# Where the first quantised-weight unit and the transposed padding mask are loaded, and where VectorE waits for the mask

**Profiler page.** The page is one execution under the profiler, slowest core; times in us unless marked ns, Lnnn a source line. Parts: engine busy times, 40 slices in busy tenths (PEclk is TensorE's granted clock), DMA queues, the critical chain, the costliest instruction groups (busy, mean ns, idle before and its releaser), DMA issues. The chain is left out here.

```text
span 1464.1 us, 29786 instructions
## 1 busy us (share of the span) xinstructions
PE 1292.1 (88%) x8832; PEld 949.8 (65%) x8847; DVE 1042.8 (71%) x2336; ACT 920.9 (63%) x3577; POOL 754.2 (52%) x1068
## 2 busy tenths in 40 slices
PE   3899999999963899999999999999999994359991
PEld 2234444444432688888888888888888883349991
DVE  6466666666544888888888888888888877835554
ACT  1245454554534988888888888888888863313230
POOL 2355464645432566666666666666655542723331
PEclk8799999999985999999999999999999996569996
DMA  6443333323002311011110111101120005422225
GB/s 128 110 78 54 71 57 65 68 54 70 15 1 79 113 37 37 0 36 36 36 36 0 36 36 36 36 0 36 38 70 1 2 1 176 138 77 80 90 73 172
DMA packets 134339, 83.50 MB, mean 57 GB/s; under 512 B 67309, under 2 KB 129774, under 8 KB 134256
## 3 DMA queue, kind: packets, MB, share of 16 engines
q1 hardware_dynamic: 125280, 72.50, 19.4%
q0 software_dynamic: 3744, 8.43, 1.6%
q10 hardware_dynamic: 5232, 1.54, 0.5%
HBM read 50.01 MB, written 34.00 MB: 57 GB/s over the span
## 5 line engine op out<-in xcount | busy, mean ns | idle before, releaser
L1358 POOL TENSOR_TENSOR head_rstd<-head_rstd,minus_half 128x4 f32<-128x4 f32 x192 | 240.8, 1254 | 15.0
L1348 ACT ACTIVATE squares<-ps 128x128 bf16<-128x128 f32 x768 | 202.1, 282 | 49.9 <-PE ps L1320 39.7
L1320 PE MATMUL ps<-l_wb,xq 128*128 128x512 f16 (+1 forms) x1024 | 211.3, 329 | 6.7 <-DVE xq L1282 4.6
L1428 POOL TENSOR_TENSOR prob<-prob,rinv 128x512 f32<-128x512 f32 x128 | 135.5, 1058 | 118.0 <-DVE rinv L1423 116.5
L1415 ACT ACTIVATE prob<-ps,nmax 128x128 f32<-128x128 f32 x512 | 182.7, 384 | 11.4 <-DVE nmax L1408 11.4
L1378 ACT ACTIVATE headsT<-ps,l_hln 128x256 f32<-128x256 f32 (+1 forms) x256 | 166.6, 678 | 25.6 <-PE ps L1371 25.6
L1348 ACT ACTIVATION_READ_ACCUMULATOR squares<-ps 128x1 f32 x768 | 163.5, 214 | 0.0
L1364 DVE TENSOR_TENSOR heads_n<-ps,head_rstd 128x512 f32<-128x512 f32 x192 | 131.5, 685 | 38.8 <-POOL head_rstd L1358 38.8
L656 DVE TENSOR_REDUCE nmax<-ps 128x4 f32<-128x512 f32 x128 | 85.1, 682 | 75.4 <-PE ps L649 75.2
L1320 PEld LDWEIGHTS ps<-l_wb,xq 128*128 (+1 forms) x1024 | 101.0, 99 | 53.6 <-DVE xq L1282 5.0
L1401 PE MATMUL ps<-headsT 128*128 128x128 f32 x1024 | 135.2, 275 | 0.3 <-issue 0.3
(11 more groups left out here) (303 smaller groups left out, 2762.6 us busy)
## 6 DMA issues: line engine op xcount, KB each, us to landing
slots<-blank_slot SPq DMA_DIRECT2D x16, 1161.0 KB, 5.6
taken<-slots SPq DMA_DIRECT2D x23, 258.0 KB, 2.8
w_out_raw<-in_wprojT SPq DMA_DIRECT2D x8, 512.0 KB, 4.4
raw<-in_winT SPq DMA_DIRECT2D x4, 1024.0 KB, 9.2
raw<-in_woutT SPq DMA_DIRECT2D x4, 1024.0 KB, 6.1
back<-picked SPq DMA_DIRECT2D x8, 512.0 KB, 7.2
q_stack<-q_parts SPq DMA_DIRECT2D x48, 64.0 KB
k_blocks<-k_parts SPq DMA_DIRECT2D x192, 16.0 KB
```

The source lines that it names most:

```text
L1320: last = e.matmul(out, xq[:, k, which, slot_at], weights(k, hl, c0, n), start=(k == 0 and hl == 0), stop=(k == KD - 1 and hl == 1))
L1348: last = e.activation(squares[:, 4 * n + h, :], A[n][:, h * HD1:(h + 1) * HD1], ACT.Square, scale=HD1**-0.5, accum_out=hss[:, 4 * n + h:4 ...
L1358: e.tensor_tensor(hr[:, four], hr[:, four], t["half"][:, four], ALU.pow).then_inc(g_r[n].sem, 1)
L1428: e.tensor_tensor(prob[:, kind, :, :], prob[:, kind, :, :], spread(rinv[:, kind, :], P), ALU.mult).then_inc(g_p[kind].sem, 1)
```

**Timings so far.**

- time, median of 3: 1465.79 us (1464.54 to 1466.74)
- profiled execution: its time: 1465.79 us
- profiled execution: its span: 1464.1 us
- mean granted TensorE clock: 0.935
- busy share: PE 88%, DVE 71%, ACT 63%, POOL 52%

**Task.**

```python
x = x + tanh(g_xattn[0]) * L0_xattn(_layernorm(x), ctx, causal_mask, padding_mask, Wq, bq, Wk, bk, Wv, bv, Wo, bo)
x = x + tanh(g_ffn[0])   * L0_ffn(_layernorm(x), w_up, w_down)
x = x + tanh(g_xattn[1]) * L1_xattn(_layernorm(x), ctx, ...)   # its q, k, v weights: the "units"
x = x + tanh(g_ffn[1])   * L1_ffn(_layernorm(x), Wr, Win, Wout)

def L0_xattn(X, enc, ...):                 # 32 heads of 8, in 8 groups
    q, k, v = X @ Wq.T + bq, enc @ Wk.T + bk, enc @ Wv.T + bv
    scores = where(causal | padding, -inf, q . k / sqrt(8))
    return softmax(scores) @ v @ Wo.T + bo
```

**Patch.** The transposed padding mask `padT8` is no longer loaded from ScalarE's queue in the piece "weights" but from SyncE's, behind the bulk of x. SyncE's first unit load LW 0 moves from behind the first context load to behind INT 0, and the bulk of x ("rest") stands ahead of it; "weights" is now tied to the second context load and stays where it was. `list.insert` gets its position before the pop, so LW 0 comes out directly behind INT 0. On VectorE the piece "gated" (the wait for `padT8` and for the gates, then `pad_key` and `gbo`) moves from ahead of the fifth maximum of row 0 to ahead of WM 0.

```diff
     @s.piece("rest", "sync")
     def _(e):
         load_rows(e, 2)
+        e.dma_start(padT8[:, :], a["padding"].rearrange("b t -> t b"), allow_slow_non_contiguous=True).then_inc(pad_in, 16)
...
         e.dma_start(had2[:, :], a["had128"]).then_inc(late, 16)
-        e.dma_start(padT8[:, :], a["padding"].rearrange("b t -> t b"), allow_slow_non_contiguous=True).then_inc(pad_in, 16)
...
-            ("sync", "LW", 0, 0): ("weights",), ("sync", "INS", 0, 0): ("blocks",), ("sync", "CT", 2, 0): ("rest",),
+            ("sync", "CT", 1, 1): ("weights",), ("sync", "INS", 0, 0): ("blocks",), ("sync", "LW", 0, 0): ("rest",),
...
-            ("vector", "P1", 1, 1): ("ready",), ("vector", "WM", 0, 0): ("masks", "late"), ("vector", "MX", 0, 0, 4): ("gated",), ("vector", "P1", 4, 0): ("rows",),
+            ("vector", "P1", 1, 1): ("ready",), ("vector", "WM", 0, 0): ("masks", "late", "gated"), ("vector", "P1", 4, 0): ("rows",),
         }
         steps = some(owner, -B, last)
         if owner == "sync":
-            steps.insert(1, steps.pop(steps.index(("LW", 0, 0))))
+            steps.insert(steps.index(("INT", 0, 0)), steps.pop(steps.index(("LW", 0, 0))))
```

**Forecast.** No engine was taken as the limit at the start, only transfers and each engine's program order. The first maximum 11.6 us late, less 3 to 4 us given back, made +8 us: 1474 us, range 1468 to 1481.

**After the run.** Run time went up by 0.57%.

| | before | after |
|---|---|---|
| time, median | 1465.67 us (1464.54 to 1466.74, 4 runs) | 1473.96 us (1473.31 to 1474.89, 4 runs) |
| ratio after/before | | 1.0057, 95% interval 1.004 to 1.0075 |
| span of the profiled execution | 1464.1 us | 1472.8 us |
| first maximum of row 0 | 34.12 us | 44.89 us |
| first scores of the second row | 50.35 us | 59.05 us |

A forecast was written before the change was run, and what follows sets the result against it.

The forecast's parts named there:

- No engine is the limit at the start, and the delay reaches the end whole: First attention row: waits for transfers and program order bound it; PE, busy 39.84 of 40 us later, makes up no delay.
- Direction and time: Whole kernel: slower by 8 us, 0.5%, to 1474 us; chance of slower 0.86.
- The first copies land 1 to 2 us sooner: Start: without `unit_raw` and `padT8` beside the first inputs, first stores and copies of q and k land 1 to 2 us sooner.
- The first maximum 11.6 us late: Row 0 on VectorE: the sum over late units starts near 44 us, the first maximum near 45.7 instead of 34.12.
- the units' 512 KB take 3.4 us behind the bulk: SyncE's queue: six unit loads land 3.4 us after the rows of x, at about 150 KB per us.
- 3 to 4 us come back: Second row: with x landed, its store and copies find an emptier queue, returning 3 to 4 us of the delay.

**Why the prediction was right in its time and not in every step.**

**Main cause.** The padding mask `padT8` (2 KB) and the first unit of layer 1's weights (512 KB) are loaded behind 1536 KB of x (the bulk) instead of before row 0's work, and VectorE's fixed order has the waits for both ahead of row 0's first maximum. VectorE stood idle for 11.31 us until the mask and for 1.41 us more until the unit; the first maximum moved from 34.12 to 44.89 us, TensorE's (PE's) first scores of the second row from 50.35 to 59.05, the end of the span from 1464.1 to 1472.8. With only the mask late the kernel lost 8.0 us, with only the units late 7.5, with both 8.3: the waits overlap. With only VectorE's wait for the mask moved and both loads early it lost nothing (ratio 1.0003, 0.9993 to 1.0013).

**No engine is the limit at the start, and the delay reaches the end whole: right.** PE is busy 39.84 of the 40 us from 80 us on in both kernels, and the 8.7 us between the second row's scores are 8.7 us at the first output projection and 8.7 us at the end.

**Direction and time: right.** 1474 us were forecast, 1473.96 measured.

**The first copies land 1 to 2 us sooner: right for the sum, small for the copies.** The bulk of x was issued at 29.79 instead of 31.71 us, 1.9 sooner, which is the term that the sum used. Row 0's scores, which wait for the copies, started at 29.76 instead of 33.04 us, 3.3 sooner; in the five other kernels with one or both of the loads late they started at 29.49 to 31.34. It gained nothing, as PE then waited 13.98 us for VectorE.

**The first maximum 11.6 us late: 10.8 measured, but one term was right only by its sum.** The prediction had the units' 512 KB take 3.4 us behind the bulk, at the rate of 150 KB per us. With the mask loaded early and only the units late, the last unit was there 11.2 us after the bulk was issued (30.10 to 41.34), and the bulk's own landing took 9.6 us of it: the units cost about 1.6 us, not 3.4. In the changed kernel it took 13.7 us (29.79 to 43.47), of which the bulk's landing took 10.3 and what followed 3.4. So the mask behind the bulk, to which the sum gave no time, adds about 2.4 us (13.68 less 11.24; with row 0's maxima taken ahead of the waits, 13.6 with the mask late and 11.5 with it early): it is 2 KB, but 2064 packets, and the issue behind it held SyncE for 7.06 us. That units and mask together came to the 3.4 us put down for the units alone was luck. The rate was not the bulk's own either: issued later, behind mask and units, the same bulk landed in 7.0 us, 219 KB per us. Its 10.2 us probably hold time behind row 0's copies, which no run isolated.

The Trainium skill, "DMA: Bandwidth & Descriptors", "Rules for kernel authors", says that a strided last dimension lowers to one descriptor per element. The traces agree, with about one packet for each byte of the mask: moving its 2048 bytes from ScalarE's queue to SyncE's moved 2064 packets (5232 to 3168 on one, 125280 to 127344 on the other).

**3 to 4 us come back: 2.1 did, and in only one of the two places named.** The prediction expected the second row's store of q and k parts and its copies back both to find an emptier queue with x landed. The copies did not gain: from their issue to the scores took 7.43 us before and 7.87 after. What came back lay in the store. Before, it went out 3.53 us after the first maximum (34.12 to 37.65), held by row 0's copies, which were still landing beside the bulk; after, 1.60 us (44.89 to 46.49). The copies followed the store 0.58 us sooner. The lines of the kernel before (scores of row 0, store and copies of the second row; then SyncE's waits for such copies in the first 60 us, the shorter of the two ahead of this store: us, times, longest):

```profile
33.04 0.61 PE L648 MATMUL ps<-mask,minus 128*128 128x512 bf16 x1 [8.22 <-DMA k_blocks<-k_parts]
...
37.65 0.88 SPq L603 DMA_DIRECT2D q_parts<-q_part  x2
...
42.92 0.33 SPq L616 DMA_DIRECT2D q_stack<-q_parts  x1
```
```profile
SPq L601 <- DMA q_rows<-q_parts: 6.9, 2, 4.3
```

and of the kernel after (the issue of the second row's copies, and the landing of the bulk):

```profile
51.18 0.36 SPq L616 DMA_DIRECT2D q_stack<-q_parts  x1
```
```profile
x_rows<-in_x SPq DMA_DIRECT2D x1, 1536.0 KB, 10.3
```

Added up, the delay of the second row's scores is 10.77 - 1.93 (the store) - 0.58 (the step from it to the copies) + 0.44 (the copies) = 8.70 us. The first maximum's delay was forecast 0.8 us too large and the return 1 to 2 us too large, and the errors cancelled: that the time came out at 1474 us is in part luck.

**What the prediction did not name: SyncE's order is a second way to the same loss.** With row 0's maxima taken ahead of both waits, the first maximum came at 31.70 us, 2.4 us earlier than before the change, yet the kernel still lost 6.2 us (4.1 to 8.9 by the interval): the second row's store, ready at 33.3 us, was issued at 42.39, because SyncE was held in issuing the units behind the mask. With the mask taken off SyncE's queue as well, the store left at 36.90 and the loss was 3.5 us (2.1 to 4.8); 2.0 of it are seen in the second row's scores (52.35 us), from the second unit load, which waited 2.9 us for the first to land and has the copies behind it on SyncE.

**Open.** In every kernel of the experiments that lost time, the loss is 1.0 to 1.8 us more than the delay of the second row's scores: 8.0 against 6.9 us with only the mask late, 7.5 against 6.5 with only the units late, 4.8 against 3.7 with the bulk behind both, 6.2 against 4.5 with row 0's maxima ahead of both waits, and 3.5 against 2.0 with these and the mask early. In the full change it is 8.3 against 8.7. A likely reason, not shown, is the trace that the delays are counted from: its execution took 1465.79 us, 1.5 more than the median of the kernel before on the experiments' chips. In the kernel with only the maxima moved ahead the profiled execution was also the fastest of four, and why the others took up to 3.5 us more was not settled.

**What to carry to other kernels.**

A wait costs what stands behind it in its engine's program. Before a load is moved later, find the first instruction of every in-order engine, the issuing one too, that waits for it or stands behind its issue, and set the new landing time against the time at which that instruction ran: here the sum over the unit ran at 30.03 us, and its data now came at 43.47. And two late transfers behind one bulk transfer are nearly one delay, not two, so undoing one of them gains little. Here the losses against the kernel before are 8.3 us with both late and 8.0 and 7.5 with one, differences that lie within the intervals; in the traces, undoing one brought the second row's scores forward by 1.9 and 2.2 us of 8.7.

**What the runs showed of the hardware that was not expected.**

- The issue that followed the mask's 2064 packets, with the bulk of x ahead of them, held SyncE for 7.06 and 6.90 us (a unit load) or 6.83 us (a context load). Behind the bulk alone it was 2.19 to 3.07 us, behind the mask alone 3.19, so it takes both. In all three long cases the issue ended 0.2 to 0.8 us before the bulk had landed. With row 0's maxima ahead of VectorE's waits, taking this 2 KB transfer off SyncE's queue let the second row's store go out 5.5 us sooner (42.39 to 36.90).
- The same 1536 KB took 10.3 us to land when issued right behind row 0's copies (at 29.79 us), and 7.0 us when issued 6.7 us later, behind mask and units. What its queue still held is the likely reason; no run isolated it.
- The granted clock did not follow the idle time of PE, nor did the pace of the matmuls follow it. From 30 to 40 us it was 0.50 (1.2 GHz) in the kernel before, with PE busy 6.50 us, and 1.00 (2.4 GHz) after, with 1.65. From 50 to 60 us it was 0.50 before and 1.00 after, and 0.53 after from 60 to 70: of two slow stretches one was left. Yet row 0's first score matmuls started 0.41 to 0.43 us apart at 0.50 (before, 33.04 to 34.30 us) and 0.40 to 0.43 us apart at 1.00 (after, 29.76 to 31.02 us). The clock gave nothing back that can be seen: the 8.7 us between the second row's scores were still 8.7 at the first output projection (82.5 to 91.2 us).
